# The 1x1 convolution of k and v for the first half on four row tiles, q at full width

### What does this kernel compute?

```python
q = conv2d(conv2d(x, q_w, 0), q_dw, 1, groups=c)
kv = conv2d(conv2d(x, kv_w, 0), kv_dw, 3, groups=2 * c)
k, v = (kv[:, :c], kv[:, c:])
qp = patchify(q, PATCH)
kp = patchify(k, PATCH)
of = jnp.fft.fft2(qp) * jnp.fft.fft2(kp)
out = jnp.fft.ifft2(of).real.astype(x.dtype)
out = unpatchify(out)
mu = out.mean(axis=1, keepdims=True)
var = ((out - mu) ** 2).mean(axis=1, keepdims=True)
out = (out - mu) / jnp.sqrt(var + 1e-05) * ln_w[None, :, None, None] + ln_b[None, :, None, None]
out = out * v
out = conv2d(out, proj_w, 0) + proj_b[None, :, None, None]
```

### Which lines change?

- k and v of both channel halves for the first half of rows leave the window jobs and become four jobs (`FIRST_KV`). Each band's 32 rows are the stationary operand of a matmul of its own (four row tiles, each into a PSUM bank of its own, 0 to 3), and the moving operand is the 32x64 weight that holds both channel halves, repeated for each band (`wkv_rows`, a new column block of the weights). Banks 0 and 1 are emptied by ScalarE, 2 and 3 by VectorE; the job at the image's side by VectorE alone. A job waits until the one before it is emptied.
- q of the first half uses full-width matmuls (128 rows, 128 columns) in place of two row tiles, into the banks of the tables (5, 6, 7, 4); two of its jobs follow each k and v job.
- The odd copies for the first half are issued by piece and channel half as the jobs are emptied. No window jobs are left between the first three steps.
- The batch norm constants are computed behind the evictions of the k tables, where they stood; VectorE's new copies come ahead of those.

```diff
+TABLE_BANKS = (5, 6, 7, 4)
+JOB_BANK = [TABLE_BANKS[n % 4] if p[0] == 0 else n % WINDOW_BANKS if p != PARTS[-1] else LAST_BANKS[n - FIRST_JOB[PARTS[-1]]]
+            for n, (p, _) in enumerate(JOBS)]
...
+FIRST_KV = [(KV, i) for i in NEW_PIECES[0]]
+FIRST_KV.insert(1, (SIDE, None))
...
+        def first_windows(i, cc, g):
+            return kvt[:, slot(i, cc), 0, :, :, 0:NEO].rearrange("p v c (m g) -> p (v c) m g", g=BLK)[:, :, :, g:g + BLK // 2]
+        def first_banks(cc, g):
+            return ps[:, g:g + BLK // 2, :].rearrange("p g (m s k) -> p s k m g", m=NM, s=2)[:, cc]
...
@@ sync @@
-            odd_windows((0, 0))
+            first, second, third = NEW_PIECES[0]
+            first_odd_windows(first, 0)
+            first_odd_windows(first, 1)
+            first_odd_windows(second, 0)
+            first_odd_windows(third, 0)
+            first_odd_windows(second, 1)
+            first_odd_windows(third, 1)
...
-            odd_windows((0, 1))
@@ tensor @@
+                    pe.wait_ge(qs_edge, half + 1)
+                    y0 = PATCH * patch_row(half, i)
+                    for m in range(WJ):
+                        j = 2 * (WJ * (group % 2) + m) + group // 2
+                        last = nc.tensor.matmul(bank[0:MQ].rearrange("p (c j a g) -> p a c j g", j=WJ, a=2, g=BLK // 2)[:, :, :, m, :],
+                                                qs[:, j, y0:y0 + WINQ, :].rearrange("p y x -> p (y x)"), wq, start=True, stop=True)
...
+            def first_job(n):
+                if n:
+                    pe.wait_ge(first_ev_dve, n)
+                    pe.wait_ge(first_ev_act, first_act(n))
+                kind, i = FIRST_KV[n]
+                if kind == KV:
+                    blocks = [(i, m) for m in range(NM)]
+                else:
+                    blocks = [(piece, NM) for piece in sorted(NEW_PIECES[0])]
+                for at, (piece, m) in enumerate(blocks):
+                    for g in range(BLK):
+                        last = nc.tensor.matmul(ps[:, g, 2 * C * at:2 * C * (at + 1)], xn_flat[C * g:C * (g + 1), piece, P * m:P * (m + 1)],
+                                                wkv_rows[C * g:C * (g + 1), :], start=True, stop=True)
+                last.then_inc(first_full, 1)
...
-            windows(0, END_JOB[0, 0])
+            xn_ready(1)
+            xn_ready(2)
+            for n in range(len(FIRST_KV)):
+                if n == 1:
+                    xn_ready(0)
+                first_job(n)
+                windows(2 * n, 2 * n + 2)
             make_tk()
@@ scalar @@
+            def first_job(n):
+                act.wait_ge(first_full, n + 1)
+                for cc in range(2):
+                    last = nc.scalar.activation(first_windows(FIRST_KV[n][1], cc, 0), first_banks(cc, 0), ACT.Copy)
+                last.then_inc(first_ev_act, 1)
...
-            windows(0, END_JOB[0, 0])
+            for n, (kind, _) in enumerate(FIRST_KV):
+                if kind == KV:
+                    first_job(n)
+                windows(2 * n, 2 * n + 2)
@@ vector @@
+            for n, (kind, i) in enumerate(FIRST_KV):
+                dve.wait_ge(first_full, n + 1)
+                if kind == KV:
+                    for cc in range(2):
+                        last = nc.vector.tensor_copy(first_windows(i, cc, BLK // 2), first_banks(cc, BLK // 2))
+                else:
+                    for at, piece in enumerate(sorted(NEW_PIECES[0])):
+                        last = nc.vector.tensor_copy(first_side_windows(piece), first_side_banks(at))
+                last.then_inc(first_ev_dve, 1)
             for n in range(TK):
```

More of the change, by code:

```diff
@@ L69, in window_jobs @@
     kv.insert(len(NEW_PIECES[half]), (SIDE, NEW_PIECES[half], None))
-    return kv + [(Q, row, (par, a)) for par in range(2) for row in range(2) for a in range(2)] if cc == 0 else kv
+    if half == 0:
+        kv = []
+    if cc == 1:
+        return kv
+    if half == 0:
+        return kv + [(Q, row, wg) for wg in range(NQP // NWP) for row in range(2)]
+    return kv + [(Q, row, (par, a)) for par in range(2) for row in range(2) for a in range(2)]
 JOBS = [(part, job) for part in PARTS for job in window_jobs(*part)]
-FIRST_JOB = {part: min(n for n, (p, _) in enumerate(JOBS) if p == part) for part in PARTS}
-END_JOB = {part: 1 + max(n for n, (p, _) in enumerate(JOBS) if p == part) for part in PARTS}
+END_JOB = {part: sum(p <= part for p, _ in JOBS) for part in PARTS}
+FIRST_JOB = {part: END_JOB[part] - sum(p == part for p, _ in JOBS) for part in PARTS}
 N_KV = {part: sum(p == part and job[0] != Q for p, job in JOBS) for part in PARTS}
 LAST_BANKS = 4, 5, 6, 7, 6
-JOB_BANK = [n % WINDOW_BANKS if p != PARTS[-1] else LAST_BANKS[n - FIRST_JOB[PARTS[-1]]] for n, (p, _) in enumerate(JOBS)]
+TABLE_BANKS = (5, 6, 7, 4)
+JOB_BANK = [TABLE_BANKS[n % 4] if p[0] == 0 else n % WINDOW_BANKS if p != PARTS[-1] else LAST_BANKS[n - FIRST_JOB[PARTS[-1]]]
+            for n, (p, _) in enumerate(JOBS)]
 N_JOBS = len(JOBS)
@@ L101, with first_act @@
 ODD_Q = END_JOB[1, 0] - NQP // NWP
+FIRST_KV = [(KV, i) for i in NEW_PIECES[0]]
+FIRST_KV.insert(1, (SIDE, None))
+def first_act(n):
+    return sum(kind == KV for kind, _ in FIRST_KV[:n])
 BETWEEN = spread(FIRST_JOB[0, 1], END_JOB[0, 1], STEPS - 1) + [(FIRST_JOB[1, 0] + a, FIRST_JOB[1, 0] + b) for a, b in ((0, 2), (2, 5), (5, 7), (7, 9))] + [(ODD_Q, END_JOB[1, 0])]
@@ L139 @@
         "bn1_g", "bn1_b", "bn1_m", "bn1_v", "bn2_g", "bn2_b", "bn2_m", "bn2_v"]
-DATA, N_DATA = columns([("wkv", 2 * P), ("wq", P), ("proj", BLK * C), ("alpha", EXPERTS), ("ln_w", C), ("ln_b", C)]
+DATA, N_DATA = columns([("wkv", 2 * P), ("wkv_rows", 2 * C), ("wq", P), ("proj", BLK * C), ("alpha", EXPERTS), ("ln_w", C), ("ln_b", C)]
                        + [(v, 1) for v in VECS])
@@ L153 @@
 GNB = 4
-TABLE_BANKS = (5, 6, 7, 4)
 K_BANKS = TABLE_BANKS + (5, 4, 6, 7)
@@ L226, in build @@
         cw["l3a"], cw["l3b"] = conv_w(l3w[:, 0:CW]), conv_w(l3w[:, CW:2 * CW])
-        wkv, wq = d("wkv").rearrange("p (s n) -> p s n", s=2), d("wq")
+        wkv, wq, wkv_rows = d("wkv").rearrange("p (s n) -> p s n", s=2), d("wq"), d("wkv_rows")
         w3, proj = d("w3"), d("proj").rearrange("p (g o) -> p g o", g=BLK)
@@ L324, in build @@
         win_full, win_ev = sem("win_full"), sem("win_ev")
+        first_full, first_ev_act, first_ev_dve = sem("first_full"), sem("first_ev_act"), sem("first_ev_dve")
         odd_land = {part: sem("odd_land%d%d" % part) for part in PARTS}
@@ L420, in slot, with first_side_windows, first_side_banks @@
             return SLOTS // 2 * cc + min(i, N_PIECES - 1 - i)
+        def first_windows(i, cc, g):
+            return kvt[:, slot(i, cc), 0, :, :, 0:NEO].rearrange("p v c (m g) -> p (v c) m g", g=BLK)[:, :, :, g:g + BLK // 2]
+        def first_banks(cc, g):
+            return ps[:, g:g + BLK // 2, :].rearrange("p g (m s k) -> p s k m g", m=NM, s=2)[:, cc]
+        def first_side_windows(i):
+            return kvt[:, slot(i, 0):slot(i, 1) + 1:SLOTS // 2, 0, :, :, NEO:].rearrange("p s v c g -> p s (v c) g")
+        def first_side_banks(at):
+            return ps[:, 0:BLK, 2 * C * at:2 * C * (at + 1)].rearrange("p g (s k) -> p s k g", s=2)
         def slot_pair(half, cc, h):
@@ L505, in _, with first_odd_windows @@
                 sp.dma_start(tvv[0:m, h].rearrange("p c m -> p (c m)"), vtab_in[sum(MKV[:h]):sum(MKV[:h + 1])]).then_inc(vtab_land, 16)
+            def first_odd_windows(i, cc):
+                n = FIRST_KV.index((KV, i)) + 1
+                sp.wait_ge(first_ev_dve, max(n, FIRST_KV.index((SIDE, None)) + 1))
+                sp.wait_ge(first_ev_act, first_act(n))
+                even, odd = (kvt_flat[:, slot(i, cc), e] for e in range(2))
+                sp.dma_start(odd[0:NF], even[NF:P]).then_inc(odd_land[0, cc], 16)
+                sp.dma_start(odd[NF:P, 0:C * NE - BLK], even[0:NF, BLK:]).then_inc(odd_land[0, cc], 16)
             def odd_windows(part):
@@ L609, in make_tk @@
                     if h == 0:
-                        pe.wait_ge(tq_ev, i + 1)
-                        pe.wait_ge(tq_swap, i + 1)
+                        pe.wait_ge(win_ev, jobs_in_bank(K_BANKS[n], END_JOB[0, 0]))
                     else:
@@ L648, in window_job @@
                 (half, cc), (kind, i, group) = JOBS[n]
-                if kind == Q:
+                if kind == Q and half == 1:
                     if group[1] == 0:
@@ L653, in window_job @@
                 bank = ps[:, JOB_BANK[n], :]
-                if jobs_in_bank(JOB_BANK[n], n):
+                if half == 0 and n < len(TABLE_BANKS):
+                    pe.wait_ge(tq_ev, n + 1)
+                    pe.wait_ge(tq_swap, n + 1)
+                elif jobs_in_bank(JOB_BANK[n], n):
                     pe.wait_ge(win_ev, jobs_in_bank(JOB_BANK[n], n))
@@ L683, in patch_conv @@
                 if odd:
-                    pe.wait_ge(odd_land[part], 32 * len(NEW_PIECES[half]))
+                    pe.wait_ge(odd_land[0, cc], 32 * len(NEW_PIECES[0]))
```

(13 more changed lines are left out.)

### What did one profiled run look like?

The page is one execution under the profiler, slowest core; times in us unless marked ns, Lnnn a source line. Parts: engine busy times, 40 slices in busy tenths (PEclk is TensorE's granted clock), DMA queues, the critical chain, the costliest instruction groups (busy, mean ns, idle before and its releaser), DMA issues.

```text
span 307.1 us, 10293 instructions; the slowest of 8 cores (305.5 to 307.1 us)
## 1 busy us (share of the span) xinstructions
PE 295.7 (96%) x4494; PEld 200.4 (65%) x4494; DVE 203.7 (66%) x385; ACT 146.3 (48%) x275; POOL 128.5 (42%) x171
## 2 busy tenths in 40 slices
PE   8999999999999997999999999999999999899995
PEld 3599999998799892768863433335433334478684
DVE  2650665334896589793108729966999799897565
ACT  1076168888466662585351035100885200574841
POOL 2092087477744375292001070000900465692462
PEclk9999999999999999999999999999999999999999
DMA  6999505933443019205420004700046200036633
GB/s 163 301 325 312 183 4 129 238 99 90 96 100 81 4 35 289 43 4 119 98 46 2 0 0 114 171 2 0 3 94 143 49 0 2 2 98 165 163 140 137
DMA packets 11213, 31.06 MB, mean 101 GB/s; under 512 B 1856, under 2 KB 3392, under 8 KB 10592
## 3 DMA queue, kind: packets, MB, share of 16 engines
q1 hardware_dynamic: 11120, 30.27, 36.7%
q0 software_dynamic: 48, 0.13, 0.1%
HBM read 12.92 MB, written 2.10 MB: 49 GB/s over the span
## 4 chain that ended last, share of the span: by engine, by line
PE 73%; DVE 13%; issue 6%; ACT 4%; POOL 2%; DMA 1%; SPq 1%; POOLq 0%; ACTq 0%; DVEq 0%
PE ps L781 21%; PE ps L696 10%; PE ps L796 7%; PE ps L661 6%; PE ps L577 4%; PE ps L820 4%; DVE xs L1569 3%; PE ps L640 3%; PE ps L615 2%; PE ps L712 2%; PE ps L720 2%; DVE xs L1578 2%; PE ps L914 1%; PE ps L806 1%; PE ps L749 1%
## 5 line engine op out<-in xcount | busy, mean ns | idle before, releaser
L781 PE MATMUL ps<-arena 128*32 128x512 f32 (+3 forms) x840 | 84.4, 556 | 0.3 <-DMA arena<-arena 0.2
L781 PEld LDWEIGHTS ps<-arena 128*32 128x32 f32 x840 | 32.2, 108 | 49.8 <-issue 46.9
L696 PE MATMUL ps<-arena,tv 128*64 128x64 f32 x512 | 33.1, 223 | 0.0
L696 PE MATMUL ps<-arena,tk 128*64 128x64 f32 x512 | 33.0, 223 | 0.0
L696 PEld LDWEIGHTS ps<-arena,tk 128*64 128x64 f32 x512 | 31.2, 138 | 1.3 <-issue 0.4
L696 PEld LDWEIGHTS ps<-arena,tv 128*64 128x64 f32 x512 | 31.3, 138 | 1.1 <-issue 1.1
L1072 ACT ACTIVATE arena<-ps 64x512 f32<-64x512 f32 (+1 forms) x40 | 23.5, 588 | 16.3 <-PE ps L696 15.8
L1341 DVE TENSOR_TENSOR arena<-ps,arena 64x256 f32<-64x256 f32 x32 | 13.5, 422 | 16.2 <-ACT arena L1072 15.9
L577 PE MATMUL ps<-tk 128*128 128x512 f32 (+1 forms) x42 | 22.6, 678 | 1.5 <-DVE tk L1397 1.5
L1810 POOL TENSOR_TENSOR xs<-xs,arena 128x256 f32<-128x256 f32 x16 | 13.1, 843 | 23.6 <-DVE xs L1569 23.6
L1668 POOL TENSOR_TENSOR small<-small,const 128x1 f32<-128x1 f32 x4 | 2.2, 561 | 48.7 <-DVE small L1303 48.7
(11 more groups left out here) (174 smaller groups left out, 599.3 us busy)
## 6 DMA issues: line engine op xcount, KB each, us to landing
arena<-arena SPq DMA_DIRECT2D x32, 132.0 KB, 2.4
arena<-arena SPq DMA_DIRECT2D x16, 196.0 KB, 3.1
arena<-arena SPq DMA_DIRECT2D x10, 288.0 KB, 4.8
arena<-arena SPq DMA_DIRECT2D x10, 287.0 KB, 4.6
arena<-k_toeplitz SPq DMA_DIRECT2D x1, 2048.0 KB, 17.2
tv<-v_table SPq DMA_DIRECT2D x2, 1024.0 KB, 21.2
xs<-x_rows SPq DMA_DIRECT2D x8, 256.0 KB, 3.6
arena<-arena SPq DMA_DIRECT2D x16, 119.0 KB, 2.3
```

The source lines that it names most:

```text
L696: last = nc.tensor.matmul(ps[NF * v:NF * (v + 1), b, c:BANK:NCH], t[:, h, ch0 + c, :], kvt[:, slot_pair(half, cc, h), odd, v, ch0 - CC * c ...
L781: last = nc.tensor.matmul(ps[C * r:C * (r + 1), n if bank is None else bank, W * q.start:W * q.stop], w[:, r, dx, :], buf[:, q0 + q.start: ...
```

### How fast was the old version?

| | |
|---|---|
| time, median of 3 | 308.87 us (308.6 to 309.2) |
| the profiled execution | 308.88 us, span of its slowest core 307.1 us |
| TensorE busy | 295.7 us, 96% |
| weight loads (PEld) busy | 200.4 us, 65% |
| VectorE busy | 203.7 us, 66% |
| ScalarE busy | 146.3 us, 48% |
| GpSimd busy | 128.5 us, 42% |
| granted TensorE clock | 1.00 in every stage of the first 71.5 us |

### What happened to the run time?

The kernel needs nearly the same time, 0.47% more.

The changed kernel takes 310.36 us (median of 6, 309.8 to 310.9) where the kernel before took 308.93 us beside it (median of 6, 308.4 to 309.4): a ratio of 1.0047, 95% interval 1.0035 to 1.0058. It is slower by 1.4 us. The profiled execution took 310.87 us; the span of its slowest core, core 0, is 309.0 us, the others 306.8 to 308.6.

The account below looks back on a forecast made before the run. TensorE's instructions were taken to set the time while no partner falls behind: 4.5 us saved, less 0.8 and 2.2 us of waits, leaves 1.5 us and a little more, giving 307.2 us, range 304.8 to 311.8.

Parts of the forecast that it names:

- Row tiles: k and v on four row tiles: overlapping loads give about 29 ns an instruction, 6.4 us in all, against 12.1 us before.
- The strongest way to the other side: k and v row tiles: loads run one behind the other, 59 ns each, 12.7 us, ending near 312.5 us; slower overall 0.29.
- Full-width q: First-half q at full width: 64 instructions at 112 ns, 7.1 us, 1.2 us more than on two row tiles.
- The wait for q's strips: Ahead of the tables: strips are ready at 21.2 us, the first row-tiled job ends near 20.4, costing 0.8 us.
- The wait behind the batch norm constants: Third step's q bank needs the first product, wanted after 7.0 us but coming after 9.2: 2.2 us lost.
- saved TensorE time: First-half k, v and q: cheaper row-tiled k and v, less the dearer full-width q, save 4.5 us.
- a term that was sized too small: Work taken from between the steps: it ran slower there, so moving it saves a little more than 1.5 us.

### Why was the prediction wrong?

The forecast was 307.2 us, 1.7 us faster; the kernel became 1.4 us slower, 310.36 us.

**The main cause.** The change does save TensorE time, but it moves the k tables later, and with them VectorE's batch norm constants, which stand ahead of VectorE's first product. The third step of the patch convolution, in its q part, waits for that product, 2.3 to 2.5 us on seven cores and 3.7 us on the slowest, and in or just behind that wait the granted clock falls on six of eight cores. A second wait, 1.0 us longer than before, stands ahead of the inverse transform, from a turn of PSUM banks. With the constants computed ahead of the k tables and the banks turned back, and all else of the change kept, the kernel took 305.94 us, 2.8 us less than before the change and 4.4 us less than the changed kernel: these waits and what they bring are the loss.

**Row tiles, right.** The forecast priced their instructions at 29 ns, reading from q, which ran on two row tiles before at 46 ns, that loads of different tiles overlap; the trace has 30 ns (64 in 1.94 us), 6.65 us for all of k and v against 6.4 us forecast. The strongest way to the other side, loads one behind the other at 59 ns, did not come. One reading on the way was off: 165 ns for a load of 100 columns and 192 ns for one of 128 are 27 ns for 28 columns, about 1 ns a column and not 0.8; 100 columns alone would by that be nearer 96 than 80 ns, and that the loads overlap follows either way.

**Full-width q, mis-sized.** It was priced at 112 ns an instruction from the k and v matmuls, 7.1 us; it took 120 ns, 7.7 us; why is not shown. The wait for q's strips, which GpSimd prepares, came as forecast: 0.9 us on the slowest core against 0.8. In all, the work between the q tables and the first k table grew by 3.4 us, where 2.5 us were forecast.

**The wait behind the batch norm constants, right in cause and nearly in size.** 2.2 us were forecast and 2.3 to 2.5 us came, save on the slowest core. There the last of the constants took 1.55 us in place of 0.61, while GpSimd ran its next operations, and the wait was 3.7 us.

**The step that failed: the wait was charged at its own length.** The sum took 4.5 us of saved TensorE time, less 0.8 us for the strips and 2.2 us for the third step's q. It left out that the clock is an outcome and not a constant. It was 1.00 in all rows before, where TensorE's only wait between the first k table and the inverse was 0.5 us. Behind the new wait it fell to 0.50, and k tables to inverse took 42.9 to 43.1 us on four of the cores where it fell, against 41.4 us on one where it held: 1.5 us. The other core where it held took 42.8 us, but 1.1 us of that is a standstill at its first k table matmul. The same price shows with the waits kept: filling only the first with matmuls that nobody reads gained nothing (310.56 us), as the clock then fell behind the second on four cores; filling both took the kernel to 309.16 us, 1.2 us less than the changed kernel.

**What it did not look at: the bank of the last q window.** The forecast followed the work that moves and not the running count that gives each job its bank. The first inverse transform waited 1.5 us for ScalarE in place of 0.5. With the banks turned back alone the wait was 0.5 us again, the mean span of all cores fell by 1.0 us, and the time by 0.5 us.

Together: 0.9 us more ahead of the tables, 1.0 us at the inverse and 1.5 us of slow clock turn the 1.7 us gain into a loss of about 1.7 us; 1.4 us were measured. The difference fits a term that was sized too small: the k and v work that left the steps had taken 6.6 us there, where the forecast priced it at 6.1 us and added 0.2.

### What carries over to other kernels?

When work is taken out of a steady stream, the partners who were hidden by it come to light: ask of each wait that follows whether its releaser's own chain moved too, and put side work (here constants that are needed much later) where its engine is idle, not ahead of a product that others wait for. A wait of TensorE costs its length and, if the clock falls, the slow run behind it, and the slowest of eight cores sets the time; filling one wait can hand the fall to the next. Where buffers are given out by a running count, taking jobs out of the count changes who waits for whom at places far from the change.

### What did the runs show of the hardware that was not expected?

The batch norm constants on VectorE are tiny and still cost microseconds beside GpSimd. In the changed kernel two subtractions of 128x1 took 3.17 us on the slowest core, while GpSimd cut q strips. It was so in the kernel before, where four multiplications took 3.39 us beside the same cutting, hidden under TensorE's work. Computed ahead of the tables, with GpSimd idle, what stands behind the powers takes 1.3 us in all; the timeline of VectorE on core 4 with the constants moved there:

```profile
29.28 0.36 DVE L1353 TENSOR_TENSOR small<-data,small 128x1 f32<-128x1 f32 x4
29.55 0.23 DVE L1355 TENSOR_TENSOR small<-data 128x1 f32<-128x1 f32 x2
...
29.94 0.61 DVE L1361 SCALAR_TENSOR_TENSOR small<-small,data 128x1 f32<-128x1 f32 x4
```

The Trainium skill (SBUF — State Buffer, SBUF: two separate sides) describes a port pair that a VectorE operation with two SBUF inputs and a GpSimd operation that reads SBUF cannot hold together: the first to start has it for its whole instruction. The rows agree in kind, 3.17 us against 0.23 us for the same two subtractions, both of whose inputs lie in SBUF.

Whether the clock falls in a given wait differs from core to core in one execution. In the changed kernel it fell on six of eight cores, in or behind waits of 2.4 to 3.7 us, and not on two with 2.3 and 2.4 us. The 1.5 us wait ahead of the inverse brought it on four of eight once the first wait was filled, and on none of eight in the traced execution with the constants computed early. What decides it on one core was not tried.

In the changed kernel and its variants TensorE stands still on some cores for up to 2.1 us just behind its first k table matmul, which no core did before. What holds it was not tried and stays open.
